# Attention front half in float32, residual inside the out-projection's accumulation, softmax row sums on GpSimd

## The edit

- The float16 halves go: the front's weights (g, mv, pt) and operands (eT, xT) are float32, and key and value products use 64 rows with two row halves side by side.
- h is no longer made ahead. The variance is taken as a quadratic form, e C e (a product with C, a multiplication with e and a reduction), and the residual is a third product (eT with pt) in the out-projection's accumulation; VectorE adds the output bias there.
- The exponentials no longer accumulate row sums. GpSimd folds the 128 probabilities of each head to 16 in three additions, and VectorE reduces the rest.
- The reciprocals' transposes move from the mix to behind the probabilities' transposes, and ScalarE's copy of them moves behind the copy of the probabilities.
- Front units per group go from 11 to 8, and the loop runs four groups a turn, not two.

```diff
@@ attention, tensor @@
-            def project_raw(G, k):
...
+            def quadratic(G, q4):
+                pe.wait_ge(front_read, before(G - 2, RAW) + 1)
                 for s in range(GS):
+                    last = pe.matmul(ps_f[:, 0, s * ED:(s + 1) * ED], eT[:, q4, s * P:(s + 1) * P], a["c"][:, :],
+                                     start=True, stop=True)
+                last.then_inc(z_done, 1)
...
+            def keys(G, par, k):
...
+                for u in range(2):
+                    r = slice(u * ED, (u + 1) * ED)
+                    pe.matmul(ps_f[:, u, :], a["g"][r, k - K0 + u, :], xT[r, par, :], start=True,
+                              stop=True).then_inc(front_done, 1)
...
             def slot(g, s, q4):
...
                     pe.wait_ge(p_copied, n - 1)
                     wait(pe, o_normed, n - 2)
-                    pe.wait_ge(widened, n - 1)
                     mix(s % 2, par if s > 1 else 1 - par, (s - 2) % GS).then_inc(mixed, 1)
...
                     last.then_inc(p_turned, 1)
+                if is_seq(n - 2):
+                    pe.wait_ge(widened, n - 1)
+                    for k in range(DT):
+                        last = pe.transpose(ps_o[:, (DT + k) * P:(DT + k + 1) * P],
+                                            inv_wide[:, s % 2, k * P:(k + 1) * P], t["ident32"][:, :])
+                    last.then_inc(inv_turned, 1)
                 if front[1]:
                     front[1]()
                 if is_seq(n - 2):
+                    wait(pe, h2_done, n - 2)
+                    e_cols = slice((s - 2) % GS * P, ((s - 2) % GS + 1) * P)
+                    pe.matmul(ps_y[:, 0:DM], eT[:, q4 if s > 1 else (q4 + 3) % 4, e_cols], a["pt"][:, :],
+                              start=True, stop=False)
                     pe.wait_ge(o_normed, n - 1)
-                    wait(pe, h2_done, n - 2)
                     for k in range(DT):
                         last = pe.matmul(ps_y[:, 0:DM], oT[:, s % 2, k * P:(k + 1) * P], a["wo"][:, k, :],
-                                         start=k == 0, stop=k == DT - 1)
+                                         start=False, stop=k == DT - 1)
@@ attention, scalar @@
                     for q in range(H):
-                        last = act.activation(lg[:, b, q, :], lg[:, b, q, :], ACT.Exp, bias=row_max[:, b, q:q + 1],
-                                              accum_out=sums[:, b, q:q + 1])
+                        last = act.activation(lg[:, b, q, :], lg[:, b, q, :], ACT.Exp, bias=row_max[:, b, q:q + 1])
                     last.then_inc(exped, 1)
-                if is_seq(n - 2):
-                    act.wait_ge(mixed, n - 1)
-                    wait(act, o_normed, n - 2)
-                    act.copy(inv_T[:, :], ps_o[:, DT * P:2 * DT * P]).then_inc(inv_copied, 1)
                 if front and front[0]:
                     front[0]()
                 if is_seq(n - 1):
                     act.wait_ge(p_turned, n)
                     wait(act, mixed, n - 2)
                     act.copy(pT[:, b, :, :].rearrange("p (u q) j -> p u (q j)", u=2), ps_p[:, :, :]).then_inc(p_copied, 1)
+                if is_seq(n - 2):
+                    act.wait_ge(inv_turned, n - 1)
+                    wait(act, o_normed, n - 2)
+                    act.copy(inv_T[:, :], ps_o[:, DT * P:2 * DT * P]).then_inc(inv_copied, 1)
@@ attention, gpsimd @@
-            def add_bias(G):
...
+            def fold_probs(n, b):
+                pool.wait_ge(exped, n)
+                wait(pool, summed, n - 2)
+                half, quarter, eighth = P // 2, P // 4, P // 8
+                pool.tensor_tensor(fold[:, b, :, :], lg[:, b, :, 0:half], lg[:, b, :, half:P], ALU.add).then_inc(folded, 1)
+                pool.wait_ge(folded, 3 * n - 2)
+                pool.tensor_tensor(fold[:, b, :, 0:quarter], fold[:, b, :, 0:quarter], fold[:, b, :, quarter:half],
+                                   ALU.add).then_inc(folded, 1)
+                pool.wait_ge(folded, 3 * n - 1)
+                pool.tensor_tensor(fold[:, b, :, 0:eighth], fold[:, b, :, 0:eighth], fold[:, b, :, eighth:quarter],
+                                   ALU.add).then_inc(folded, 1)
@@ attention, vector @@
-            def split_raw(G, par):
...
-            def stats_h(G):
...
+            def multiply_z(G, par):
+                dve.wait_ge(z_done, G + 1)
+                wait(dve, var1_done, G)
+                dve.tensor_tensor(z_e[:, :, :], ps_f[:, 0, 0:GS * ED].rearrange("p (s d) -> p s d", d=ED),
+                                  a["emb_rows"][:, par, :, :], ALU.mult).then_inc(z_times_e, 1)
+
+            def sum_variance(G):
+                dve.wait_ge(z_times_e, G + 1)
                 wait(dve, rstd_step, G * 3)
+                dve.tensor_reduce(var1[:, :], z_e[:, :, :], AX_X, ALU.add).then_inc(var1_done, 1)
...
                 if is_seq(n - 3):
                     dve.wait_ge(projected, n - 2)
-                    if s == 3:
-                        dve.wait_ge(residual, g + 1)
-                    dve.tensor_tensor(h2[:, n - 3, :], ps_y[:, 0:DM], h2[:, n - 3, :], ALU.add).then_inc(h2_done, 1)
+                    dve.tensor_tensor(h2[:, n - 3, :], ps_y[:, 0:DM], a["bout"][:, :], ALU.add).then_inc(h2_done, 1)
...
                 if is_seq(n - 1):
-                    dve.wait_ge(exped, n)
+                    dve.wait_ge(folded, 3 * n)
+                    dve.tensor_reduce(sums[:, :], fold[:, 1 - b, :, 0:P // 8], AX_X, ALU.add).then_inc(summed, 1)
+                    dve.wait_ge(summed, n)
                     dve.reciprocal(inv_sum[:, :].rearrange("p (a u) -> p a u", u=2),
-                                   sums[:, 1 - b, :].rearrange("p (u a) -> p a u", u=2)).then_inc(inverted, 1)
+                                   sums[:, :].rearrange("p (u a) -> p a u", u=2)).then_inc(inverted, 1)
```

More of the change, by code:

```diff
@@ L236, in _ @@
             act.copy(mq[:, :, :], mqk[:, 0:HP, :]).then_inc(act_fold, 1)
+            act.wait_ge(pe_fold, 3)
+            act.mul(c_unit[:, :], ps_m[:, 1, :], 1.0 / DM).then_inc(act_fold, 1)
+            act.wait_ge(act_fold, 3)
+            act.mul(c_unit[:, :], c_unit[:, :], a["scale"][:, 0:1]).then_inc(act_fold, 1)
+            act.wait_ge(act_fold, 4)
+            act.mul(a["c"][:, :], c_unit[0:ED, :], a["scale"][0:ED, 0:1]).then_inc(act_fold, 1)
+            act.wait_ge(pe_fold, 5)
+            act.copy(a["mv"][:, :], ps_w[:, 0, 0:DM]).then_inc(act_fold, 1)
+            act.mul(a["pt"][:, :], ps_w[0:ED, 1, 0:DM], a["scale"][0:ED, 0:1]).then_inc(act_fold, 1)
         @block.vector
@@ L274, in _ @@
                 step()
[L276 to L281, removed]
+            dve.wait_ge(pe_fold, 4)
             for parity in range(2):
                 ps = (ps_ge, ps_go)[parity][:, 0:HP * ED].rearrange("p (c d) -> p c d", d=ED)
[L284 to L292, removed]
+                dve.tensor_scalar(a["g"][:, :, parity * ED:(parity + 1) * ED], ps, QK_SCALE, None, ALU.mult).then_inc(fold, 1)
         @block.tensor
         def _(pe):
-            pe.wait_ge(consts, 9)
+            pe.wait_ge(consts, 7)
             pe.wait_ge(hashing, 10)
@@ L302, in _ @@
             for k in range(DT):
-                last = pe.matmul(ps_m[:, :], ones[:, :], p_nat[:, k, :], start=k == 0, stop=k == DT - 1)
+                last = pe.matmul(ps_m[:, 0, :], ones[:, :], p_nat[:, k, :], start=k == 0, stop=k == DT - 1)
             last.then_inc(pe_fold, 1)
@@ L312, in _ @@
             last.then_inc(pe_fold, 1)
-            pe.wait_ge(act_fold, 4)
+            for k in range(DT):
+                last = pe.matmul(ps_m[:, 1, :], pc_dup[:, k, :, :].rearrange("p u d -> p (u d)"), pc_dup[:, k, 0, :],
+                                 start=k == 0, stop=k == DT - 1)
+            last.then_inc(pe_fold, 1)
+            pe.wait_ge(act_fold, 2)
             for pair in range(HP):
@@ L406, in attention @@
         pT = sb("pT", [P, 2, H, P], F32)
-        sums = sb("sums", [P, 2, H], F32)
+        fold = sb("fold", [P, 2, H, P // 2], F32)
+        sums = sb("sums", [P, H], F32)
         inv_sum = sb("inv_sum", [P, H], F32)
@@ L421, in attention @@
         ps_y = ctx.enter_context(nc.psum_tensor("ps_y", [P, 512], F32))
-        e_split = sem("e_split")
         front_done = sem("front_done")
         front_read = sem("front_read")
-        stats1 = sem("stats1")
+        z_done = sem("z_done")
+        z_times_e = sem("z_times_e")
+        var1_done = sem("var1_done")
         rstd_step = sem("rstd_step")
-        residual = sem("residual")
-        x_split = sem("x_split")
+        x_normed = sem("x_normed")
+        raw_wait = sem("raw_wait")
         scores = sem("scores")
@@ L438, in attention @@
         widened = sem("widened")
+        inv_turned = sem("inv_turned")
+        folded = sem("folded")
+        summed = sem("summed")
         inv_copied = sem("inv_copied")
@@ L461, in attention @@
         block = ctx.enter_context(nc.Block())
```

(149 more changed lines are left out.)

147 lines of the change are left out of this document (52 added, 95 removed).

## What the kernel has to compute

```python
h = einsum('btd,md->btm', emb_weight[hash(ids)], proj_weight) * scale
x = (h - mean(h)) / sqrt(var(h) + 1e-05)
q, k = split(x @ W_qk); v = x @ W_v                  # 8 heads, q and k of 64, v of 32
attn = softmax(q @ k.T / 8 + conv[:, clipped_distance])
h = h + (attn @ v) @ W_out + b_out
```

## Baseline

| what | value |
|---|---|
| time, median of 3 runs | 1043.18 us (1040.95 to 1043.3) |
| profiled execution | 1042.52 us, its span 1040.7 us |
| busy share of the span | PE 83%, DVE 81%, ACT 69%, POOL 19% |
| busy in the attention stretch from 200 to 320 us | ACT 107.93 us, DVE 100.10, PE 93.40, POOL 39.94 |
| busy in the preparation stretch from 30 to 55 us | DVE 20.93 us, PE 12.28, ACT 11.14, POOL 11.13 |
| copy of inv_T out of PSUM (ACT, line 748) | mean 353 ns, 57 in the stretch from 60 to 440 us |

### Profiler output for the unedited kernel

One profiled execution on the slowest core, in us unless ns is written; L12 is line 12 of the kernel. 1 busy time (PEld: TensorE's weight loads), 2 busy tenths in 40 slices (PEclk: granted clock), 3 DMA queues, 4 the chain that ended last, 5 costly groups with the idle time before them and its releaser, 6 DMA issues.

```text
span 1040.7 us, 18380 instructions
## 1 busy us (share of the span) xinstructions
PE 867.2 (83%) x5732; PEld 510.9 (49%) x5732; DVE 837.9 (81%) x1282; ACT 722.9 (69%) x1579; POOL 201.8 (19%) x221
## 2 busy tenths in 40 slices
PE   4477777777777777773999999999979999499998
PEld 4344444444444444442344444444424444288887
DVE  4767888888888888875477768899988999978885
ACT  1368888888888888882233338888879999634332
POOL 4433333333333331100000002333310000000000
PEclk9989999999999999996899999999989999799999
DMA  7000000000000000000476778888856666747762
GB/s 231 9 6 26 26 27 25 25 25 25 25 25 25 25 26 22 21 21 27 139 256 218 249 251 281 265 283 278 286 170 191 195 200 199 278 160 238 248 216 76
DMA packets 62117, 138.43 MB, mean 133 GB/s; under 512 B 22208, under 2 KB 33792, under 8 KB 61952
## 3 DMA queue, kind: packets, MB, share of 16 engines
q1 hardware_dynamic: 59600, 135.64, 38.3%
q0 software_dynamic: 2048, 2.10, 1.0%
q10 hardware_dynamic: 432, 0.22, 0.1%
HBM read 65.59 MB, written 68.16 MB: 129 GB/s over the span
## 4 chain that ended last, share of the span: by engine, by line
PE 32%; DMA 7%; ACT 4%; DVE 4%; issue 3%; POOL 2%; SPq 1%; DVEq 0%; POOLq 0%; ACTq 0%
PE ps_c L1617 19%; PE ps_c L1263 12%; DMA work<-gate_scratch 6%; POOL work L1357 2%; ACT work L1316 1%; ACT work L1319 1%; DVE big L1395 1%; ACT wgate_hl L1322 1%; DMA work<-level_scratch 1%; SPq L1176 1%; DVE big L1420 0%; DVE xq_hl L1464 0%; DMA work<-work 0%; DMA level_scratch<-work 0%; DVE wgate_hl L1402 0%
## 5 line engine op out<-in xcount | busy, mean ns | idle before, releaser
L1617 PE MATMUL ps_c<-xq_hl,wup_hl 128*128 (+1 forms) x1152 | 255.4, 382 | 11.8 <-DVE amax L1390 6.0
L742 ACT ACTIVATE lg<-lg,row_max 128x128 f32<-128x128 f32 x512 | 197.4, 390 | 0.1
L1617 PEld LDWEIGHTS ps_c<-xq_hl,wup_hl 128*128 128x128 f16 x1152 | 111.6, 98 | 154.6 <-DVE amax L1390 11.9
L1263 PE MATMUL ps_c<-wdown_hl,work 128*128 128x256 f16 x1152 | 127.5, 274 | 7.5 <-DVE work L1471 7.5
L613 PE MATMUL ps_probs<-ident,lg 128*128 128x128 f32 x512 | 71.9, 285 | 73.2 <-ACT lg L742 73.1
L1617 PE MATMUL ps_c<-xq_hl,wgate_hl 128*128 (+1 forms) x576 | 127.0, 384 | 7.0 <-DVE xq_hl L1375 7.0
L1263 PEld LDWEIGHTS ps_c<-wdown_hl,work 128*128 128x128 f16 x1152 | 113.4, 98 | 21.6 <-issue 7.8
L1285 ACT COPY big<-ps_c 128x1536 f32<-128x1536 f32 x32 | 46.1, 1440 | 100.3 <-PE ps_c L1617 97.9
L1329 ACT CAST work<-xq_hl 128x1536 f16<-128x1536 int16 x32 | 47.1, 1472 | 81.8 <-DVE xq_hl L1464 81.8
L613 PEld LDWEIGHTS ps_probs<-ident,lg 128*128 128x128 f32 x512 | 56.4, 143 | 91.8 <-ACT lg L742 91.8
L742 ACT ACTIVATION_READ_ACCUMULATOR lg<-lg,row_max 128x1 f32 x512 | 97.3, 190 | 0.0
(11 more groups left out here) (189 smaller groups left out, 1472.8 us busy)
## 6 DMA issues: line engine op xcount, KB each, us to landing
gate_scratch<-big SPq DMA_DIRECT2D x32, 768.0 KB, 3.3
work<-gate_scratch SPq DMA_DIRECT2D x32, 768.0 KB, 4.5
level_scratch<-work SPq DMA_DIRECT2D x32, 384.0 KB, 2.5
work<-level_scratch SPq DMA_DIRECT2D x32, 384.0 KB, 3.4
qu_scratch<-work SPq DMA_DIRECT2D x32, 384.0 KB, 2.6
xq_hl<-qu_scratch SPq DMA_DIRECT2D x16, 768.0 KB, 5.6
h_scratch<-big SPq DMA_DIRECT2D x16, 512.0 KB, 2.6
xq_hl<-h_scratch SPq DMA_DIRECT2D x16, 512.0 KB, 6.4
```

Of the source, the lines that this page charges most:

```text
L742: last = act.activation(lg[:, b, q, :], lg[:, b, q, :], ACT.Exp, bias=row_max[:, b, q:q + 1], accum_out=sums[:, b, q:q + 1])
L1263: last = pe.matmul(ps_c[b % 2][:, s // 2, s % 2 * DM:(s % 2 + 1) * DM], o_hl[:, b % 2, xh, k * GT + s * P:k * GT + (s + 1) * P], t["wdown" ...
L1617: last = pe.matmul(ps[:, f, :], w[:, wh, k, cols], xq[:, xh, k, tok], start=i == 0, stop=i == len(terms) - 1)
```

## On the chip

Change in run time: +0.76%.

The changed kernel took 1048.10 us (median of 9 runs, 1045.19 to 1053.45) against 1040.95 us for the kernel before (9 runs, 1038.35 to 1043.3): ratio 1.0076, 95% interval 1.0054 to 1.0097. It is slower, by about 7 us. The forecast was 1025 us, faster.

The account below looks back on a forecast made before the run. It took a ring through the moved reciprocals (4.1 us plus 1.8 to 2.5 for exponentials) as the bound, at 6.2 us a slot: 15 us saved over 64 slots, plus 3 in the preparation; 1025 us, range 1003 to 1047.

Parts of the forecast that it names:

- ScalarE as the bound before: Attention pipeline before the change: ScalarE is the fullest engine, 107.9 of 120 us in the middle stretch; a slot takes 6.44 us.
- The accumulator reads: ScalarE's exponentials: removing the reads, 190 ns each but partly overlapped, was estimated to save 0.9 to 1.4 us a slot.
- What is left on each engine: Per slot: ScalarE near 4.7 us, VectorE about 5.0; TensorE gains about 0.5, saving about half of it in the front.
- A ring that takes 4.1 us beside the exponentials: Moved reciprocals: transposes, probabilities' copy, inv_T copy, oT and row maxima, with hops, take 4.1 us between exponentials.
- The ring's total of 5.9 to 6.6 us: Attention slot: 4.1 us plus 1.8 to 2.5 for the exponentials; 6.2 us taken, saving 15 us over 64 slots.
- the adverse case: Exponentials keep 0.3 us pitch; ring, TensorE's float32 work and fold wait reach 6.7 us a slot, 1057 us; slower 0.16.
- TensorE's order as a second limit at 6.1 us: TensorE in the attention slot: its own instruction order also needs about 6.1 us.
- The fold beside the ring: GpSimd's fold of 896 elements takes about 2.4 us beside the ring and ends before the row maxima do.
- The preparation gives 3 us: Preparation, where VectorE is 84% busy from 30 to 55 us: another 3 us saved.

Follow-up runs that it names:

- the ring cut: Changed kernel with VectorE taking the row maxima ahead of the oT product: 1019.48 us, ratio to the kernel before 0.9785.

## Afterwards

### Why the prediction was wrong

The main cause of the measured outcome: the change put the reciprocals' transposes and ScalarE's copy of them (inv_T) behind those of the probabilities. VectorE takes the next row maxima only after the product that needs that copy (oT), so this closed a ring: each slot's exponentials wait, through the other steps, for those of the slot before. In the timeline of one slot it takes 6.6 us: exponentials 2.5 us up to the transposes, transposes 1.2 up to the probabilities' copy, that copy 0.91 to the next instruction, inv_T 0.41, oT 0.34, row maxima 1.25. The kernel before needed 6.47 us a slot. With the row maxima taken ahead of that product, and no work removed, the changed kernel fell from 1048 to 1019 us (ratio to the kernel before 0.9785, 0.9749 to 0.9821); with the reciprocals put back in their old places it fell to 1013 us (0.9734, 0.9702 to 0.9766). So everything else in the change is together worth about 28 us, and the move of the reciprocals costs 35.

The ring takes the gain away; it does not alone make the 7 us of loss. Three slots of four took 6.53 to 6.61 us, much as in the kernel before (6.36 to 6.60). The fourth took 7.0 us in the mean, on a longer arm of the ring: the keys wait for VectorE's product of the quadratic form, and ScalarE copies these keys ahead of the exponentials. In the trace thirteen such slots, of 6.65 to 7.39 us, add 5.5 us against slots of 6.54; this is an estimate of what the arm costs, and no run removed it.

Point by point:

- **ScalarE as the bound before: borne out.** It was 107.9 of 120 us busy, and its exponentials followed the instruction before them without a gap.
- **The accumulator reads, taken as worth 0.9 to 1.4 us a slot: too high.** Eight exponentials with their reads took 3.24 us up to the transposes, eight without take 2.5. That is about 0.75 us. The read of 190 ns overlapped the next exponential by half: the start-to-start time went from 0.39 to 0.29 us.
- **What is left on each engine: two numbers right, one of them by luck, and one wrong.** VectorE was taken at 5.0 us a slot and took 5.1 (92.66 of 120 us, slots of 6.57). ScalarE was taken at 4.7 and took 4.65, but 5.8 less the reads as priced and three copies of 0.6 in four slots gives 3.9 to 4.4. TensorE was to gain 0.5 us a slot by the residual product and save half of it in the front, 0.25 in all; it rose by 0.65 (5.03 to 5.69), and without that product it still stood at 5.24, so the front saved it nothing.
- **A ring that takes 4.1 us beside the exponentials: right.** It measured 4.1 to 4.2 us.
- **The ring's total of 5.9 to 6.6 us, taken as 6.2: the step that failed.** The mis-sized term is the exponentials, taken at 1.8 to 2.5 us in part because the reads were priced too high: they took 2.5 up to the transposes, so the ring took 6.5 to 6.6 and saved nothing against 6.44. The whole range was in sight, and the adverse case (exponentials 0.3 us apart, 6.7 us a slot, slower) was written down as the rival and given 0.16. Its slot was nearly right and its make-up was not: the exponentials' pitch alone brings the ring to 6.6, and the residual product added nothing. The longer arm was not in the sum at all.
- **TensorE's order as a second limit at 6.1 us: not as taken.** With the residual product left out, the changed kernel gained nothing (1051 us); with the ring cut, leaving it out gained nothing either (0.9764 against 0.9785, intervals overlapping). The 6.11 us slot of the kernel with the row maxima first agrees with the number, but the product's share of TensorE's work is not what makes it; in the trace two slots of four are held at 5.86 us by ScalarE's copies ahead of the exponentials, and the one with the quadratic form takes 7.6 us. What would shorten these was not tried.
- **The fold beside the ring: right in size, in part wrong in place.** It took 2.6 us (1274, 726 and 454 ns and their hops) where 2.4 was estimated. That it ends before the row maxima holds in three slots of four. In the fourth GpSimd makes two gathers first, and VectorE then waited for the fold 0.26 to 0.70 us ahead of the product that the longer arm needs; the longest wait stands in the longest slot. How much of the 5.5 us is the fold's was not tried.
- **The preparation gives 3 us: right.** The first bias addition came 2.6 us earlier, and VectorE's busy time from 30 to 55 us fell from 20.93 to 17.16 us. Not forecast was the longer drain, 1.6 us.

A busy share could not have told this. The Trainium skill (Perfetto Trace Analysis, Identifying the Most-Contended Engine) has one take the engine with the highest occupancy and optimise it first. Here that engine went from 107.9 to 85.0 of 120 us, and the slots grew by 0.10 us. With the reciprocals put back, the rest of the change, which relieves that engine, did give 28 us. So the measurement does not refute the rule; it shows a case where the gain was lost, since a dependency through three engines took over at once.

The fold's three sizes differ by (1274 - 454)/384, 2.1 ns an element. The trace agrees here with the Trainium skill's GPSIMD Engine Reference (Elementwise — side-by-side cycle accounting), which puts a two-input tensor operation at about 2.6 cycles an element; with the 1.2 GHz that the section uses, that is an estimate of 2.2 ns.

### What to carry to other kernels

In a software pipeline, an instruction that moves behind another may join two short chains into a ring of one turn. Add up every ring before pricing what an engine saves, with the waits that an in-order queue adds by its order alone, and for every kind of slot: here three slots of four ran on one arm and the fourth on a longer one. When the range of a ring's sum holds the present time per turn, its middle is no forecast; find the row that fixes its open term, or give the far side its full chance. The cure can be as cheap as an exchange of two instructions: here one reduction placed ahead of a product that waits gave back 29 us.

### What the runs showed of the hardware

The accumulator read of an exponential shows 190 ns in the profile and costs 0.09 us: it is 0.39 us from the start of one exponential to the start of the next with it, 0.29 without.

Narrow float32 products filled their time with weight loads. In the changed kernel the quadratic form's four products of 64 columns took 1.10 us, nearly as long as the keys' two products of 512 columns, 1.13 us (both groups are of one slot, in time order; x is the number of instructions, two for each product):

```profile
252.08 0.96 PEld L520 LDWEIGHTS ps_front<-c_quad,eT 64*128 64x128 f32 x8 [0.20 <-issue]
252.08 1.10 PE L520 MATMUL ps_front<-c_quad,eT 64*128 64x64 f32 x8
...
255.42 0.30 PEld L540 LDWEIGHTS ps_front<-xT,g 64*128 64x128 f32 x4 [1.24 <-DVE z_e L824]
255.42 1.13 PE L540 MATMUL ps_front<-xT,g 64*128 64x512 f32 x4 [1.00 <-DVE z_e L824]
```

The eight weight loads of the narrow products fill 0.96 of the 1.10 us, the four of the wide ones 0.30 of 1.13. That the loads set the narrow products' time is read from these rows; no run tried it.
